# Scores of two heads in row tiles of 64 array rows, with both heads' Q in one tile

**Profile.** The page is one execution under the profiler, slowest core; times in us unless marked ns, Lnnn a source line. Parts: engine busy times, 40 slices in busy tenths (PEclk is TensorE's granted clock), DMA queues, the critical chain, the costliest instruction groups (busy, mean ns, idle before and its releaser), DMA issues.

```text
span 4770.1 us, 44313 instructions; the slowest of 8 cores (4740.1 to 4770.1 us)
## 1 busy us (share of the span) xinstructions
PE 3590.2 (75%) x14712; PEld 1435.7 (30%) x14712; DVE 1285.9 (27%) x2076; ACT 1329.3 (28%) x1573; POOL 282.4 (6%) x522
## 2 busy tenths in 40 slices
PE   2246666799999999995777777752899976577776
PEld 0012222344434444442222222211344432122222
DVE  3333330033023103302222222225211112544333
ACT  1100000011011101101666666621111100456663
POOL 1000000000000000000000000001111100000000
PEclk8568888899999999998999999975999999899998
DMA  3247777834434334431011211134444421122212
GB/s 71 70 130 199 206 198 189 211 133 146 146 133 141 142 141 142 150 141 27 12 18 36 44 38 33 36 88 112 71 75 73 74 48 27 22 56 51 45 36 69
DMA packets 139086, 450.92 MB, mean 95 GB/s; under 512 B 15568, under 2 KB 15728, under 8 KB 122480
## 3 DMA queue, kind: packets, MB, share of 16 engines
q0 software_dynamic: 73632, 218.42, 22.0%
q1 hardware_dynamic: 65232, 229.67, 14.0%
HBM read 490.23 MB, written 73.40 MB: 118 GB/s over the span
## 4 chain that ended last, share of the span: by engine, by line
PE 54%; DMA 16%; DVE 14%; ACT 9%; issue 5%; DVEq 1%; SPq 0%; ACTq 0%; POOL 0%; POOLq 0%
PE pst L747 8%; ACT a16t L1543 8%; PE pst L761 7%; PE pst L864 4%; PE pb L864 4%; DMA a32t<-l_u 4%; PE pb L1481 3%; PE pb L1005 3%; DMA a16t<-s_g 3%; PE pst L941 3%; PE pst L952 3%; PE pst L1507 3%; PE pst L1512 3%; PE pb L1486 2%; PE pst L1395 2%
## 5 line engine op out<-in xcount | busy, mean ns | idle before, releaser
L1543 ACT ACTIVATE a16t<-pst 128x1024 bf16<-128x1024 f32 x832 | 852.2, 1024 | 449.7 <-PE pst L1512 377.9
L747 PE MATMUL pst<-xn_sb,a16t 128*128 128x512 bf16 x2304 | 590.4, 403 | 195.8 <-DVE a16t L695 167.6
L761 PE MATMUL pst<-xn_sb,a16t 128*128 128x512 bf16 x2304 | 558.9, 386 | 0.0
L774 ACT ACTIVATE a32t<-pst 128x512 f32<-128x512 f32 x288 | 172.0, 597 | 1107.6 <-PE pst L747 1107.6
L782 DVE TENSOR_TENSOR a32t<-a32t,pst 128x512 f32<-128x512 f32 x256 | 175.9, 687 | 1119.1 <-PE pst L761 1113.2
L1481 PE MATMUL pb<-a16t 128*65 128x512 bf16 x832 | 331.3, 398 | 179.1 <-DVE a16t L1560 92.9
L1507 PE MATMUL pst<-a16t 128*128 128x512 bf16 x832 | 338.3, 407 | 163.2 <-DVE a16t L1440 103.5
L747 PEld LDWEIGHTS pst<-xn_sb,a16t 128*128 128x128 bf16 x2304 | 225.5, 102 | 510.0 <-issue 288.1
L1512 PE MATMUL pst<-a16t 128*128 128x512 bf16 x832 | 339.1, 408 | 0.0
L1486 PE MATMUL pb<-a16t 128*65 128x512 bf16 x832 | 328.9, 395 | 0.0
L761 PEld LDWEIGHTS pst<-xn_sb,a16t 128*128 128x128 bf16 x2304 | 230.6, 100 | 290.2 <-issue 32.6
(11 more groups left out here) (156 smaller groups left out, 2788.2 us busy)
## 6 DMA issues: line engine op xcount, KB each, us to landing
a16t<-s_g POOLq DMA_DIRECT2D x108, 512.0 KB, 5.0
a16t<-s_u SPq DMA_DIRECT2D x108, 512.0 KB, 4.1
a32t<-l_u SPq DMA_DIRECT2D x32, 1024.0 KB, 10.0
a16t<-s_d SPq DMA_DIRECT2D x27, 1024.0 KB, 5.9
a16t<-s_d POOLq DMA_DIRECT2D x27, 1024.0 KB, 5.4
s_g<-a16t SPq DMA_DIRECT2D x36, 512.0 KB, 6.9
s_u<-a16t SPq DMA_DIRECT2D x36, 512.0 KB, 8.0
s_d<-a16t SPq DMA_DIRECT2D x18, 1024.0 KB, 7.1
```

Of the source, the lines that this page charges most:

```text
L747: li = t.matmul(pb[gp_][:, :], a16t[:, o_gb[wp] + hc * 256 + ici * 128: o_gb[wp] + hc * 256 + ici * 128 + 128], xn_sb[:, hc * T + tc * TC: ...
L761: li = t.matmul(pb[up_][:, :], a16t[:, o_ub[wp] + hc * 256 + ici * 128: o_ub[wp] + hc * 256 + ici * 128 + 128], xn_sb[:, hc * T + tc * TC: ...
L1543: return s.activation(a16t[:, o_pt[kp4]:o_pt[kp4] + 2 * TC], pst[kp][:, 0:1024], AF.Exp, scale=0.125)
```

**Old kernel.**

| What | Value |
|---|---|
| time, median of 2 runs | 4765.98 us (4764.02 to 4767.94) |
| span of the profiled execution, slowest core | 4770.1 us (all cores 4740.1 to 4770.1) |
| TensorE matmul busy | 3590.2 us (75%) |
| TensorE weight load busy (overlaps) | 1435.7 us (30%) |
| VectorE busy | 1285.9 us (27%) |
| ScalarE busy | 1329.3 us (28%) |
| exponentials of attention, L1543 | 832, 852.2 us busy, 449.7 us idle before them, of it 377.9 us released by the scores of L1512 |
| mean granted TensorE clock | 0.904 of full speed |

**Task.**

```python
xn = _layernorm(x, axis=-1)
s = attention(xn)                 # 16 heads of 64
g = _silu(ffn(xn))                # layer 0: 16 experts, 4 chosen, + 2 shared; layer 1: gated, 3072 wide
x = x + s * g
```

```python
# layer 0: 16 query heads, 4 key/value heads, rotary embedding, no mask
Q = _apply_rope((x @ Wq).reshape(B, N, HQ, HD), cos, sin)
K = _apply_rope((x @ Wk).reshape(B, N, HKV, HD), cos, sin)
scores = jnp.einsum('bhqd,bhkd->bhqk', Q, K) / jnp.sqrt(jnp.float32(HD))
out = jnp.einsum('bhqk,bhkd->bhqd', jax.nn.softmax(scores, axis=-1), V)
# layer 1: 16 query and 16 key/value heads, biases, causal mask, no rotary embedding
scores = jnp.einsum('bqhi,bkhi->bhqk', Q, K) / jnp.sqrt(jnp.float32(HEAD_SIZE)) + mask
vals = jnp.einsum('bkhi,bhqk->bqhi', V, jax.nn.softmax(scores, axis=-1))
```

**Change tried.** Q of both heads goes into one tile, head a in partitions 0 to 63 and head b in 64 to 127, without zeros: one VectorE operation over 128 partitions writes it in place of two over 64. A score matmul then reads only its head's 64 partitions of K and Q, so that it uses 64 array rows: the first matmul of a step rows 0 to 63, the second rows 64 to 127. The second pair of Q tiles and the memsets of the zeros go.

```diff
--- before.py
+++ after.py
@@ -1041,7 +1041,6 @@
             o_kfm = a16.alloc(nkv * T)
             o_vtm = a16.alloc(16 * 65 * nvh)
             o_qa = [a16.alloc(TC) for _ in range(2)]
-            o_qb = [a16.alloc(TC) for _ in range(2)]
             o_qt = a16.alloc(TC) if L == 0 else None
             o_bvb = a16.alloc(1024) if L == 1 else None
             o_pt = [a16.alloc(2 * TC) for _ in range(3)]
@@ -1081,9 +1080,6 @@
                         a16t[:, o_vtm + tt * 65 * nvh:
                              o_vtm + (tt + 1) * 65 * nvh].rearrange(
                             "p (h w) -> p h w", w=65)[:, :, 64:65], 1.0)
-                for i in range(2):
-                    v.memset(a16t[64:128, o_qa[i]:o_qa[i] + TC], 0.0)
-                    v.memset(a16t[0:64, o_qb[i]:o_qb[i] + TC], 0.0)
                 return v.memset(a16t[:, o_nrm:o_nrm + 2 * TC], 0.0)
             op_ms = P.add("V", f_msets, deps=fence, name=f"C{L}msets")
 
@@ -1432,29 +1428,19 @@
                                             a16t[:, o_cs + qc * TC:
                                                  o_cs + (qc + 1) * TC], ALU.mult)
                             v.drain()
-                            v.tensor_tensor(a16t[0:64, o_qa[wp]:o_qa[wp] + TC],
-                                            a32t[0:64, o_rt:o_rt + TC],
-                                            a32t[0:64, o_rt + TC:o_rt + 2 * TC],
-                                            ALU.add)
-                            v.drain()
                             return v.tensor_tensor(
-                                a16t[64:128, o_qb[wp]:o_qb[wp] + TC],
-                                a32t[64:128, o_rt:o_rt + TC],
-                                a32t[64:128, o_rt + TC:o_rt + 2 * TC], ALU.add)
+                                a16t[:, o_qa[wp]:o_qa[wp] + TC],
+                                a32t[:, o_rt:o_rt + TC],
+                                a32t[:, o_rt + TC:o_rt + 2 * TC], ALU.add)
                         dqr = [op_qrot, op_cs, op_ms, pv.get(("stl", wp))]
                         q_ready = P.add("V", f_qrope, deps=dqr,
                                         name=f"C0qrope{qc}.{p}")
                     else:
                         def f_qev(v, p=p, wp=wp):
-                            v.tensor_scalar(a16t[0:64, o_qa[wp]:o_qa[wp] + TC],
-                                            pst1[0:64, 0:512],
-                                            cst32[0:64, C_BQK + p: C_BQK + p + 1],
-                                            None, ALU.add)
-                            v.drain()
                             return v.tensor_scalar(
-                                a16t[64:128, o_qb[wp]:o_qb[wp] + TC],
-                                pst1[64:128, 0:512],
-                                cst32[64:128, C_BQK + p: C_BQK + p + 1],
+                                a16t[:, o_qa[wp]:o_qa[wp] + TC],
+                                pst1[:, 0:512],
+                                cst32[:, C_BQK + p: C_BQK + p + 1],
                                 None, ALU.add)
                         dqr = [op_qmm, op_ms, pv.get(("stl", wp))]
                         q_ready = P.add("V", f_qev, deps=dqr,
@@ -1505,15 +1491,15 @@
 
                         def f_st(t, kc=kc, kp=kp, kch=kch, wp=wp):
                             t.matmul(pst[kp][:, 0:512],
-                                     a16t[:, o_kfm + kch * T + kc * 128:
+                                     a16t[0:64, o_kfm + kch * T + kc * 128:
                                           o_kfm + kch * T + kc * 128 + 128],
-                                     a16t[:, o_qa[wp]:o_qa[wp] + TC],
+                                     a16t[0:64, o_qa[wp]:o_qa[wp] + TC],
                                      start=True, stop=True)
                             return t.matmul(
                                 pst[kp][:, 512:1024],
-                                a16t[:, o_kfm + kch * T + kc * 128:
+                                a16t[64:128, o_kfm + kch * T + kc * 128:
                                      o_kfm + kch * T + kc * 128 + 128],
-                                a16t[:, o_qb[wp]:o_qb[wp] + TC],
+                                a16t[64:128, o_qa[wp]:o_qa[wp] + TC],
                                 start=True, stop=True)
                         dst_ = [q_ready, kv_last]
                         if kc >= 2:
```

**Forecast.** Attention was taken as bound by ScalarE's exponentials alternating with TensorE's matmuls, and by waits at 64 borders between pairs of heads. Savings of 49 + 26 + 20 + 8 = 103 us gave about 4665 us, range 4615 to 4745.

**Effect.** The kernel now needs 0.86% less time.

The changed kernel took 4722.42 us (4722.33 to 4722.51, 2 runs), against 4765.98 us before: a ratio of 0.9914, 95% interval 0.9886 to 0.9943, or 43.6 us less. In a second measurement it came out at 0.9921 (0.9894 to 0.9948). The forecast was 4665 us, 101 us less: the direction and the range held, the size was more than twice too large, and the likeliest of its three outcomes, over 2% faster (0.50), did not come.

A forecast was written before the change was run, and what follows sets the result against it.

The forecast's parts named there:

- the likeliest of its three outcomes: Whole kernel: over 2% faster, chance 0.50; the others were within 2%, 0.43, and slower, 0.07.
- 49 us for one VectorE operation less on each of 64 borders: Between pairs of heads: one add over 128 partitions replaces two half-adds, saving 0.76 us each, all on the path.
- 0.05 us for each step with a projection matmul: Attention loop, 384 steps with an output-projection matmul: side-by-side scores save 0.05 of the 0.08 us excess, 20 us.
- The 8 us for layer 1's masked steps: Attention loop in layer 1: row tiles save 8 us over its 128 masked steps.
- 26 us for the side-by-side scores at the 64 borders: First scores of each pair of heads: if both halves run side by side, an estimated 0.4 us less per border.
- a falling clock as the way to a slower kernel: Attention loop: TensorE less busy, 448 steps without projection grow some 0.4 us each, about 4870 us; slower had chance 0.07.
- 54 us for row tiles: Attention: side-by-side scores save 26 us at borders, 20 in steps with projection, 8 in layer 1's masked steps.

**Why the prediction was right and wrong.**

The main cause of the measured 43.6 us is VectorE's merged write of Q, and not the row tiles of TensorE (two half-height matmuls, on 64 array rows each, side by side): an add over 128 partitions took 0.69 us, as long as each of the two over 64 that it replaces, so one operation goes from the path between two pairs of heads (a border). With the merged write alone, the scores on all 128 array rows (each matmul then adds up the scores of both heads, with the count and shape of matmuls of the kernel before), the kernel took 0.987 of the time before, 62 us less. With the row tiles alone, Q written in two halves, it took 0.999. The row tiles, added to the merged write, cost about 20 us (0.9914 - 0.987 = 0.0044 of 4766 us), because TensorE then spends more of attention at its lower clock. With matmuls that nobody reads added where TensorE waits at the borders, the changed kernel took 0.9771 of the time before.

Means from the traces, in us, from the first to the last exponential of each layer over all 8 cores, with the share of that time at 1.2 GHz; then, over a chunk's 8 pairs on the cores with complete records, the time from the end of Q's write to the fifth exponential of a pair:

| Kernel | layer 0, us | layer 1, us | Q to 5th exponential, layer 0, third chunk | the same, layer 1, fourth chunk |
|---|---|---|---|---|
| before | 889.5 (15%) | 645.4 (12%) | 6.84 | 6.64 |
| changed | 865.7 (25%) | 625.1 (24%) | 6.99 | 6.28 |
| merged write alone | 867.6 (15%) | 606.2 (4%) | 6.58 | 5.65 |
| row tiles alone | 886.6 (25%) | 654.7 (26%) | 6.96 | 6.63 |
| changed, matmuls added at borders | 819.4 (1%) | 612.1 (13%) | 5.51 | 5.54 |
| merged write alone, matmuls added | 832.8 (1%) | 605.9 (5%) | 5.61 | 5.65 |

The two layers' savings, 889.5 - 865.7 = 23.8 and 645.4 - 625.1 = 20.3, sum to 44.1 us, as much as the whole result. Outside these stretches the two programs are the same but for the zeros that are no longer written, and that part varies: 3209 and 3224 us in two profiles of the changed kernel.

- **Right: 49 us for one VectorE operation less on each of 64 borders.** The wait of TensorE's first scores fell from 3.23 to 2.48 us in layer 0. The merged write alone brought 21.9 us in layer 0 (32 x 0.76 = 24.3 expected) and 39.2 in layer 1, where the shorter wait also let the clock stay up: its lower level went from 12% to 4%.
- **Right in the mechanism, right in the size: 0.05 us for each step with a projection matmul.** The two halves start 0.01 us apart, and such a step went from 1.25 to 1.20 us; with the merged write alone it stayed at 1.25. There are 344 such steps and not 384, as in layer 1's second and third chunk some take two or four of the matmuls. The 8 us for layer 1's masked steps were not measured by themselves.
- **Wrong: 26 us for the side-by-side scores at the 64 borders, 0.4 us each.** The first exponential did come earlier, by 0.3 us in layer 0 and 0.2 in layer 1. But the step took this for a gain of the whole pair. TensorE, through with its scores sooner, waits longer for VectorE (0.96 us instead of 0.55 in layer 1), the clock falls or stays down, and the matmuls of the next steps take 0.60 to 0.63 us instead of 0.38. Against the merged write alone the fifth exponential came 0.41 us later in layer 0 and 0.63 later in layer 1. Putting the two matmuls that wait for VectorE there behind the next scores did not help: 0.9933 of the time before.
- **The failing step is thus a clock taken as given.** The sum used durations at the clock of the kernel before for a change that takes work from TensorE, and the granted clock did not stay where it was. The forecast did name a falling clock as the way to a slower kernel, but placed it in the steady steps: there it did not fall; a step without projection takes 1.17 us before and after. It fell around the borders: from a pair's first scores to its fifth exponential, in layer 0's third chunk, TensorE was at 1.2 GHz for 53% of the time with the merged write alone, for 90% in the changed kernel, and not at all with the added matmuls. In layer 1's first chunk it fell ahead of the border too, where Q's eight projection matmuls took 3.62 us at one border, and 1.89 with the merged write alone.
- **The rest of the sum.** The forecast's 54 us for row tiles (26 + 20 + 8) became about minus 20. Even with the clock up, where matmuls that nobody reads fill the borders, row tiles are worth 832.8 - 819.4 = 13.4 us in layer 0: 0.05 us in 192 steps with projection and 0.1 us at each of 32 borders (the fifth exponential after 5.51 us instead of 5.61) make 12.8 of them. A pair of half-height matmuls between full-height ones holds TensorE for 0.63 us from one V matmul to the next; three full-height ones hold it for 3 x 0.22 = 0.66.

What stays open: in layer 1 the added matmuls did not bring the clock to the same height with and without row tiles (13% and 5% at the lower level), so that the row tiles' own worth there is measured only where both were at the full clock: in the second chunk a pair took 16.3 us with them and 16.6 without. Nor was it tried what about the row tiles lets the clock fall, the shorter busy time of TensorE or the half of its rows that each matmul leaves out.

The Trainium skill, "TensorEngine Tiling (Array Packing)", Key Properties, says that a change of tiling mode drains TensorE. The trace agrees, and gives the price: 0.31 us from start to start from a full-height matmul to a half-height one, 0.22 between equals. The Trainium skill, "TensorE: Matmul & The Clock Gate", Part 1, says that the throttled clock is the default state and activity releases it. The trace agrees: the share at 1.2 GHz follows the work at the borders, 25% of layer 0 with row tiles, 15% without, 1% with added matmuls.

**What to carry to other kernels.**

When a change takes work from TensorE near a wait, read the granted clock behind that wait first, and price the following matmuls at both levels: here 0.63 us for each instead of 0.38 took back more than all that half-height matmuls gave. A pair of half-height matmuls between full-height ones pays for two changes of tile, nearly as much as the one matmul that it saves (0.63 us instead of 0.66 from one V matmul to the next). Pair behind pair, as at a border, they start 0.21 us apart, so a longer stretch of them alone should gain more; that was not tried. A VectorE operation over 64 partitions took as long as one over 128, so two halves on the path are worth merging. When one edit carries two changes, run each alone: here one was worth more than the whole, and the other less than nothing.

**What was not expected of the hardware.**

Eight matmuls that nobody reads in a wait of 2.48 us, and three or four in shorter ones, made the kernel 68 us faster: 0.9771 against 0.9914 of the time before (0.0143 of 4766 us), with the share at the lower clock in layer 0 going from 25% to 1%. That is more than the whole change brought. And in layer 1 of the changed kernel, TensorE's clock fell around two waits of 1.01 and 0.96 us with four half-height score matmuls between them; with waits of 1.01 and 0.55 us and four full-height ones it stayed up.
